# A metaformer block on one core: another order of SyncE's transfers, and the router products behind the value products of column 2

**Profiler page.** The page is one execution under the profiler, slowest core; times in us unless marked ns, Lnnn a source line. Parts: engine busy times, 40 slices in busy tenths (PEclk is TensorE's granted clock), DMA queues, the critical chain, the costliest instruction groups (busy, mean ns, idle before and its releaser), DMA issues.

```text
span 929.1 us, 25119 instructions
## 1 busy us (share of the span) xinstructions
PE 798.7 (86%) x8805; PEld 656.3 (71%) x8805; DVE 712.8 (77%) x1993; ACT 613.2 (66%) x1451; POOL 610.9 (66%) x697
## 2 busy tenths in 40 slices
PE   3799799999999999998999999897642989998894
PEld 2567677777677777777777777676432888988894
DVE  4678778897888888898888888986763767776673
ACT  2276567766677676676767666575512988988884
POOL 5426465447776677866678776585754777777775
PEclk9599899999999999999999999899755999999998
DMA  3364346445565545645445554433742333333320
GB/s 83 85 148 98 94 118 146 115 98 135 146 176 141 148 120 136 162 122 155 110 115 141 132 151 108 108 108 108 206 112 62 97 104 106 106 104 103 92 74 20
DMA packets 108266, 108.97 MB, mean 117 GB/s; under 512 B 15953, under 2 KB 75320, under 8 KB 108145
## 3 DMA queue, kind: packets, MB, share of 16 engines
q1 hardware_dynamic: 70657, 75.81, 32.9%
q0 software_dynamic: 9056, 17.14, 6.1%
q10 hardware_dynamic: 28432, 14.43, 5.6%
HBM read 27.15 MB, written 29.43 MB: 61 GB/s over the span
## 4 chain that ended last, share of the span: by engine, by line
PE 41%; DVE 24%; DMA 10%; issue 9%; ACT 6%; POOL 6%; SPq 3%; ACTq 0%; DVEq 0%; POOLq 0%
DMA out_dram<-result,rows_in 5%; PE bank L1188 5%; POOL out_dram L524 5%; PE bank L1180 4%; PE bank L1144 4%; PE bank L1173 4%; PE bank L1205 4%; PE bank L1191 4%; PE bank L1236 3%; PE bank L1146 3%; PE bank L1145 3%; DVE qk_parts L803 3%; SPq L313 2%; DMA stack<-max_t 2%; DMA rows_in<-placed 2%
## 5 line engine op out<-in xcount | busy, mean ns | idle before, releaser
L524 POOL DMA_INDIRECT out_dram<-result,rows_in x155 | 153.4, 990 | 60.0 <-issue 38.5
L808 DVE TENSOR_REDUCE row_max<-bank 128x8 bf16<-128x1024 f32 x128 | 155.9, 1218 | 37.9 <-PE bank L1173 37.9
L453 POOL TENSOR_TENSOR rstd<-var_eps,pow_half 128x8 f32<-128x8 f32 (+1 forms) x36 | 55.0, 1528 | 194.0 <-DVE var_eps L779 168.2
L576 ACT ACTIVATE prob<-bank 128x1024 f32<-128x1024 f32 x128 | 131.3, 1026 | 62.5 <-PE bank L1180 61.2
L489 POOL DMA_INDIRECT placed<-payload,row_of x128 | 129.8, 1014 | 41.7 <-issue 35.3
L549 ACT ACTIVATE qk_parts<-bank 128x512 bf16<-128x512 f32 x128 | 76.5, 598 | 82.0 <-PE bank L1146 77.6
L803 DVE TENSOR_TENSOR qk_parts<-bank,qk_parts 128x512 bf16<-128x512 f32 x128 | 87.5, 684 | 39.1 <-ACT qk_parts L549 38.4
L705 ACT ACTIVATE act_h<-bank,pair_w 128x128 f32<-128x128 f32 x310 | 96.8, 363 | 17.5 <-PE bank L1394 17.5
L1144 PE MATMUL bank<-t_hi,w_hi 128*128 128x512 f32 x192 | 92.4, 481 | 18.2 <-DVE qk_parts L803 12.5
L1394 PE MATMUL bank<-in_t,pair_w 128*128 128x128 f32 x620 | 96.5, 279 | 0.4 <-DVE pair_w L1114 0.4
L1405 PE MATMUL bank<-w_pairs,act_h 128*128 x620 | 96.0, 277 | 0.1
(11 more groups left out here) (155 smaller groups left out, 2059.0 us busy)
## 6 DMA issues: line engine op xcount, KB each, us to landing
stack<-qk_parts SPq DMA_DIRECT2D x384, 128.0 KB
placed<-blank ACTq DMA_DIRECT2D x31, 332.5 KB
rows_in<-placed SPq DMA_DIRECT2D x155, 66.5 KB, 2.0
xres<-in_x_dram SPq DMA_DIRECT2D x32, 256.0 KB, 2.7
out_dram<-result,rows_in POOLq DMA_INDIRECT x155, 2.3
placed<-payload,row_of POOLq DMA_INDIRECT x128, 3.6
b_pairs<-blank SPq DMA_DIRECT2D x1, 1777.8 KB
stack<-max_t SPq DMA_DIRECT2D x64, 4.0 KB
```

The source lines that it names most:

```text
L524: nc.gpsimd.indirect_dma_start(out_rows, bass.IndirectOffsetOnAxis(ap=rows_in[:, t % RING_IN, NUMBER:ROW].bitcast(I32), axis=0), result[:, ...
L576: nc.scalar.activation(prob[:, c % 2], score_exp, ACT.Exp, scale=SCALE).then_inc(prob_ready, 1)
L808: nc.vector.tensor_reduce(row_max[:, c, :], score_max, AX_X, ALU.max).then_inc(max_done, 1)
```

**Timings so far.**

| | us |
|---|---|
| median of 3 runs | 931.69 (927.79 to 937.71) |
| the profiled execution: time | 931.03 |
| the profiled execution: span | 929.1 |
| PE busy | 798.7 (86%) |
| DVE busy | 712.8 (77%) |
| ACT busy | 613.2 (66%) |
| POOL busy | 610.9 (66%) |
| SyncE's wait for stores ahead of the chunks' loads | 142.6 |

**Task.**

```python
# x: (1, 128, 128, 128) f32; 8 heads of 32; 8 experts, the best 2 of each token
def attention(msa):                       # over axis s, for each column i
    x = layernorm(msa) * gamma + beta
    Q, K, V, G = x @ Wq, x @ Wk, x @ Wv, sigmoid(x @ Wg + bg)
    scores = einsum('bsihd,btihd->bihst', Q, K) / sqrt(32)
    attn = softmax(scores, axis=-1)
    vals = einsum('bihst,btihd->bsihd', attn, V)
    return (G * vals) @ Wo + bo
x = x + attention(ln_c(x))
t = tokens(x)                             # 16384 tokens of 128
u = ln_t(t)
logits = u @ router_w.T                   # 8 per token; weights of the two highest
t = t + u + sum_of_two(weight_e * (gelu(u @ w1[e] + b1[e]) @ w2[e] + b2[e]))
```

**Patch.** SyncE, in iteration g: the transfer of the first maxima of group g + 1 goes ahead of all copies for group g + 2, ten of which follow it; the last two are issued in iteration g + 1, behind the second maxima's transfer of that group. TensorE takes the value products of column 2 ahead of the router products, and VectorE the gating of column 1 ahead of reading the logits.

```diff
-        EARLY_DMAS = 2
+        BEFORE_MAXIMA_23 = 10
...
             def iteration(g):
                 place_maxima(g, 1, act_read.of(g, "MT23"))
+                if 0 < g < GROUPS - 1:
+                    build_stacks(g + 1, BEFORE_MAXIMA_23, STACK_DMAS)
                 if g + 2 < GROUPS:
                     sp.wait_ge(ring_dve, dve_read.of(g, "K1"))
                     if g + 4 < GROUPS:
                         load(g + 4)
-                    sp.wait_ge(sexp_ready, COLS * (g + 1))
-                    build_stacks(g + 2, 0, EARLY_DMAS)
                 if g + 1 < GROUPS:
                     place_maxima(g + 1, 0, act_read.of(g, "MT01"))
                 if g + 2 < GROUPS:
-                    build_stacks(g + 2, EARLY_DMAS, STACK_DMAS)
+                    sp.wait_ge(sexp_ready, COLS * (g + 1))
+                    build_stacks(g + 2, 0, BEFORE_MAXIMA_23)
...
                 if next2:
                     project_qk("K1", g, high("K1"))
+                if here:
+                    gate_values(g, 1)
                 if 2 <= g < GROUPS + 3:
                     logits_read(g)
-                if here:
-                    gate_values(g, 1)
...
                 feature("K1")
+                if here:
+                    attend_values(2)
                 if 2 <= g < GROUPS + 3:
                     logits_item(g)
-                if here:
-                    attend_values(2)
                 next_scores(1)
```

**Outcome.** Slower: a run takes 1.1% more time than it did.

The changed kernel took 943.72 us (median of 15 runs, 938.20 to 949.89) against 931.69 us (927.79 to 939.46): a ratio of 1.0114, 95% interval 1.0090 to 1.0138. It is 1.14% slower. The profiled span went from 929.1 to 941.3 us.

A forecast was written before the change was run, and what follows sets the result against it. The prediction took TensorE as the bound, stopped briefly by gates. Late copies +6, first maxima -3, filled idle time -6 and value products started too early +3 summed to 0: 931 us, no change, range 918 to 943.

The forecast's parts named there:

- What bounds it: Attention rounds: TensorE, busy 92 to 95%, is the bound; gates stop it briefly, among them the maxima's transfers (7.8 us).
- The late copies: Last two stack copies behind the second maxima: next group's first maximum scores wait; +0.4 us on half of 30 rounds, +6 us.
- The strongest way to the slower side: Two late copies gate every round, 30 x 0.8 = +24 us less 9 saved, 947 us; slower by over 1%: chance 0.26.
- The first maxima: SyncE's first maxima transfer no longer runs behind two copies, giving back about 3 us.
- The router products: Value products fill TensorE's idle time ahead of them in 11 rounds, -6 us; in others they wait for the exponential, +3 us.

**Why the prediction was wrong.**

I had forecast 931 us and no change, from 918 to 943. The kernel took 943.72 us, 1.14% more than before.

**The main cause.** The stack is the tile from which the score products read, and twelve copies for each group must have landed in it before the next group's first scores. SyncE's new order takes two stack copies out of the time that SyncE has free ahead of the first maxima, and puts twelve copies in place of ten behind them. The stack is then whole too late for the next group's first scores. With SyncE's order alone the kernel took 942.58 us (ratio 1.0158), so the whole loss comes from there. With two copies put back ahead of the first maxima, and the last two left behind the second maxima, it took 928.17 us (ratio 0.9966), and the wait for the copies fell from 6.8 to 0.5 us.

**What bounds it: right.** I said that TensorE, 92 to 95% busy, is the bound and that gates stop it for short times. Every loss found begins with such a gate; three of the waits were followed by a stretch at half clock as well, which I had no term for.

**The late copies: right in mechanism, too small in size.** I had read that the stack would be whole about 1 us after TensorE wanted it, and yet put down 0.4 us on half of 30 rounds, 6 us. The traces show 12 rounds with 0.8 us on average, 9.6 us over all rounds: the number of rounds was about right, the loss of one was half of the true one. The last copy landed 2.62 us after its issue. With GpSimd's operations held back on both sides, as told below, SyncE's order costs 0.96%, 9 us. The step that failed here is the discount from 1 us to 0.4 us, for which I gave no reason: the rounds that were short before (17.7 to 19.5 us in these 12) lose most of the microsecond. The strongest way to the slower side, as I named it, was this cost in all 30 rounds (947 us). The measured 943.72 us lies near it by luck: 12 rounds were late and not 30, and the rest came from the collision below.

**The first maxima: no gain of their own could be shown.** I expected 3 us, since no copies run ahead of them any more. TensorE's wait for both maxima's transfers did go from 7.8 to 4.8 us. With GpSimd's operations held back on both sides it went only from 9.6 us (kernel before) to 7.9 us (SyncE's order alone). And at 437.72 us of the changed kernel the first maxima were issued with nothing just ahead, and yet the scores started 3.30 us later, with 1.07 us of idle time. How much of the fall is due to their earlier place was not isolated.

**The router products: the interval right, the time not.** I expected 6 us from filling TensorE's idle time, less 3 us for value products that wait for the exponential. The 7.0 us of wait ahead of the router products did go, and the wait for the exponential grew by 1.5 us. Alone, the swap gave 928.89 us, ratio 0.9985 (0.9950 to 1.0019), which is no measurable change: its interval is 8.9 us shorter, and 4.1 us come back just behind it, where TensorE now waits for GpSimd's `xn` (3.0 us in 12 gaps). Beside SyncE's order it seems to give back 0.44% (1.0158 to 1.0114), 4 us, which is within the intervals of the two, and 0.63% (1.0084 to 1.0021), 6 us, where GpSimd's operations were held back, the two kernels run in different jobs.

**The step that failed most: what the shift collides with was left out.** I summed gates on TensorE alone, and put the effect on the other engines at nothing. The late first scores move VectorE's work against GpSimd's, which hangs on an earlier result of VectorE. In rounds in which VectorE chooses experts for four groups, its `eq_rank` operations came to start behind GpSimd's payload operations. In the worst of these rounds they started 0.1 us behind and took 1.11 and 1.08 us in place of 0.29 each; TensorE then stood still for 2.58 us and ran 3.4 us at half clock. Four rounds behind such a choice lost 2 to 3.5 us each. With GpSimd's operations held back until the choice was made, and all of the change kept, the kernel took 931.26 us (ratio 1.0021), 0.93% less, and the three stretches of half clock at 322, 401 and 483 us were gone. The same edit makes no measurable difference to the kernel before (ratio 0.9988, 0.9959 to 1.0016). So my sum had no term for 8.7 us of the loss (from 5 to 12 by the intervals).

The sum in the measured sizes: +9 us for the late stack, +9 us for the collision, -4 to -6 us for the router swap, which makes 12 to 14 us; measured were 1.14%, 11 us. The terms were taken in different kernels and each is uncertain by some us, so the sum fits, but does not prove the single sizes.

The Trainium skill, on the page "SBUF — State Buffer", section "Who interferes with whom", states that a VectorE instruction with two SBUF inputs contends with a GpSimd instruction that reads SBUF, and that `tensor_reduce` never does. The traces agree: the operations with two SBUF inputs took 1.11 us in place of 0.29 beside GpSimd, while the reductions into `top_rank` that ran beside a payload operation kept their 0.286 us (six in the kernel before). The Trainium skill, in the section "Summary: rules for kernel authors" of the same page, says of this pair that the one that comes second stands still until the first has ended; here the `eq_rank` operations ended 0.15 us after GpSimd's, which is less than the 0.29 us that one takes alone, so the trace does not show the whole of one behind the other's end.

**What to carry to other kernels.**

Before moving a transfer behind a gate, mark the time in which the issuing engine is idle ahead of that gate: work taken out of it lengthens the serial run behind by its issue time, 1.2 us for two copies here. Add up that run from the gate to the last landing (here 0.7 + 10 x 0.7 + 0.7 + 1.2 + 2 us, and 11.8 us by the trace, from 457.66 to 469.46 us) and compare it with the moment of need in the lightest rounds, not in the mean one. And where two engines work side by side from different anchors, a shift of half a microsecond (0.49 us in the round shown) can put two-input VectorE operations onto GpSimd's; look for the nearest pair in the trace, and hold the one with slack back.

**What the runs showed of the hardware.**

Two VectorE operations of 0.29 us took 1.11 and 1.08 us when they started 0.08 to 0.11 us behind a GpSimd operation of 1.03 us, and kept their 0.29 us when they started ahead of it: in the six such rounds of the kernel before, the second of them started 0.03 to 0.09 us ahead of the GpSimd operation and ran beside it. A shift of 0.1 to 0.2 us decides over 0.8 us each.

After one wait of 2.58 us on TensorE the granted clock fell to half (1.2 GHz) for 3.4 us: a product of 512 columns took 0.76 us there, and 0.48 us just behind it. The length of the wait did not decide alone: with SyncE's order alone the clock fell in the same way at the end of waits of 2.14 and 2.35 us, and stayed full at two of 2.46 and 2.47 us.
